# Expert groups 2 to 7 with the weights stationary and 256 tokens streamed, token weights turned into PSUM

## The diff under test

Groups 0 and 1 stay as they were. For groups 2 to 7 the weight blocks (128x128) are stationary and all 256 tokens are streamed, so gate and up come out with the inner columns on the partitions and the tokens along the row, in two spans (blocks 0 and 1, and block 2). The product needs no turning and is directly the stationary operand of the down matmuls. The host reorders the inner columns of a group, so that in each block of 128 the partitions 0 to 31 belong to its first expert, 32 to 63 to the second, and so on. ScalarE widens the token weights to 32 copies per expert, TensorE turns the two tiles of them into PSUM (`spread`), and VectorE multiplies the SiLU by them, then by up, in place in PSUM.

```diff
+            def blocks_of(g, k, n, dst):
+                a, b = SPANS[n]
+                for q in range(a, b):
+                    rows = slice(q * P, (q + 1) * P)
+                    for c in range(C):
+                        last = mm3(dst[:, q - a, :], gu_hi[g % ERING][:, c, k, rows], gu_lo[g % ERING][:, c, k, rows],
+                                   h2_hi[:, c, :], h2_lo[:, c, :], c == 0, c == C - 1, shared=True)
+                return last
...
+            def spread(g):
+
+                pe.wait_ge(widened, g - FIRST + 1)
+                if g < FIRST + 2:
+                    pe.wait_ge(hvlo_done, OLD - 1 + g - FIRST)
+                else:
+                    pe.wait_ge(silT_weighed, spans_of(g - 2))
+                for t in range(QT):
+                    last = nc.tensor.transpose(spread_of(g)[:, t * P:(t + 1) * P], w_wide[:, g % 2, t, :], id_f[:, :])
+                last.then_inc(spread_done, 1)
...
+            def down_turned(g):
+                pe.wait_ge(wlo_d, g + 1)
+                for t in range(QT):
+                    tok = slice(t * P, (t + 1) * P)
+                    for k in range(GK):
+                        if t == 0 and k in (0, SPANS[1][0]):
+                            pe.wait_ge(hTlo_done, spans_of(g - 1) + (1 if k == 0 else 2))
+                        last = mm3(PS[:, BK_OUT[t], 0:M], hT_hi[:, g % 2, k, tok], hT_lo[:, g % 2, k, tok],
+                                   d_hi[g % ERING][:, k, :], d_lo[g % ERING][:, k, :], False,
+                                   g == GROUPS - 1 and k == GK - 1, shared=True)
+                    last.then_inc(downT_done, 1)
+
+            gate_turned(FIRST)
+            turn_hv(2)
+            down(1)
+            up_turned(FIRST)
+            turn_hv(3)
+            down(2)
+            spread(FIRST)
+            gate_turned(FIRST + 1)
+            down(3)
+            spread(FIRST + 1)
+            up_turned(FIRST + 1)
+            for g in range(FIRST + 2, GROUPS):
+                down_turned(g - 2)
+                spread(g)
+                gate_turned(g)
+                up_turned(g)
+            for g in range(GROUPS - 2, GROUPS):
+                down_turned(g)
...
+            def silu_turned(g, n):
...
+                nc.scalar.activation(silT[:, a:b, :], gateT(n), ACT.Silu).then_inc(silT_done, 1)
...
+                copy(hT_hi[:, g % 2, a:b, :], upT(n)).then_inc(hThi_done, 1)
...
+                copy(w_wide[:, g % 2].rearrange("p t (e r) -> p t e r", e=GE),
+                     w_tok[:, :, g * GE:(g + 1) * GE].unsqueeze(3).to_broadcast([P, QT, GE, SHARE])).then_inc(widened, 1)
...
+            def weigh_silu(g, n):
+
+                a, b = SPANS[n]
+                dve.wait_ge(spread_done, g - FIRST + 1)
+                dve.wait_ge(silT_done, spans_of(g - 1) + n + 1)
+                nc.vector.tensor_tensor(silT[:, a:b, :], spread_of(g).unsqueeze(1).to_broadcast([P, b - a, Q]),
+                                        silT[:, a:b, :], ALU.mult).then_inc(silT_weighed, 1)
+
+            def times_up_turned(g, n):
...
+                nc.vector.tensor_tensor(upT(n), upT(n), silT[:, a:b, :], ALU.mult).then_inc(hT_done, 1)
+
+            def low_turned(g, n):
...
+                nc.vector.tensor_tensor(hT_lo[:, g % 2, a:b, :], upT(n), hT_hi[:, g % 2, a:b, :].bitcast(F32),
+                                        ALU.subtract).then_inc(hTlo_done, 1)
```

More of the change, by code:

```diff
@@ L37 @@
 SIL = 5
+FIRST = 2
+OLD = FIRST * QT
+SHARE = P // GE
+SPANS = [(0, 2), (2, GK)]
 HELD = 4
@@ L181, in build @@
         h2_lo = sb("h2_lo", [P, C, Q], F32R)
+        silT = sb("silT", [P, GK, Q])
+        w_wide = sb("w_wide", [P, 2, QT, P])
+        hT_hi = sb("hT_hi", [P, 2, GK, Q], F32R)
+        hT_lo = sb("hT_lo", [P, 2, GK, Q], F32R)
         PS = ctx.enter_context(nc.psum_tensor("PS", [P, 8, T], F32))
@@ L308, in build @@
         down_done = sem("down_done")
+        gateT_done = sem("gateT_done")
+        upT_done = sem("upT_done")
+        widened = sem("widened")
+        spread_done = sem("spread_done")
+        silT_done = sem("silT_done")
+        silT_weighed = sem("silT_weighed")
+        hT_done = sem("hT_done")
+        hThi_done = sem("hThi_done")
+        hTlo_done = sem("hTlo_done")
+        downT_done = sem("downT_done")
         out_ready = sem("out_ready")
@@ L339, in steps_of, with spans_of, gateT, upT @@
             return max(n for n, (gg, _) in enumerate(ORDER) if gg <= g) + 1 if g >= 0 else 0
+        def spans_of(g):
+            return len(SPANS) * (g - FIRST + 1) if g >= FIRST else 0
+        def gateT(n):
+            a, b = SPANS[n]
+            return PS[:, BK_GATE[n], 0:(b - a) * Q].rearrange("p (k q) -> p k q", q=Q)
+        def upT(n):
+            a, b = SPANS[n]
+            return PS[:, BK_UP[n], 0:(b - a) * Q].rearrange("p (k q) -> p k q", q=Q)
+        def spread_of(g):
+            return PS[:, BK_TURN[g % 2], 0:Q]
         def up_of(s):
@@ L752, in down @@
                     last = mm3(PS[:, BK_OUT[t], 0:M], hvT_hi[:, s % 2, rows], hvT_lo[:, s % 2, rows],
-                               d_hi[g % ERING][:, k, :], d_lo[g % ERING][:, k, :], g == 0 and k == 0,
-                               g == GROUPS - 1 and k == GK - 1)
+                               d_hi[g % ERING][:, k, :], d_lo[g % ERING][:, k, :], g == 0 and k == 0, False, shared=True)
                 last.then_inc(down_done, 1)
@@ L771, in _ @@
             gate_up(2, 1)
[L772 to L779, removed]
+            turn_hv(0)
+            gate_up(3, 0)
+            gate_up(3, 1)
+            turn_hv(1)
+            down(0)
+            def blocks_of(g, k, n, dst):
+                a, b = SPANS[n]
+                for q in range(a, b):
[4 more added lines that the diff above has]
+                return last
@@ new lines, in gate_turned, with up_turned @@
+            def gate_turned(g):
+                pe.wait_ge(wlo_gu, C * (g + 1))
+                for n in range(len(SPANS)):
+                    if g == FIRST:
+                        pe.wait_ge(sil_done, OLD - 1 + n)
+                    else:
+                        pe.wait_ge(silT_done, spans_of(g - 2) + n + 1)
+                    blocks_of(g, 0, n, gateT(n)).then_inc(gateT_done, 1)
+            def up_turned(g):
+                for n in range(len(SPANS)):
+                    if g == FIRST:
+                        pe.wait_ge(hv_done, OLD - 1 + n)
+                    else:
+                        pe.wait_ge(hTlo_done, spans_of(g - 2) + n + 1)
+                    blocks_of(g, 1, n, upT(n)).then_inc(upT_done, 1)
@@ L810, in split_gu @@
                     act.wait_ge(qk_done, H)
-                reach(act, u_done, steps_of(g - ERING))
+                if g < FIRST + ERING:
+                    reach(act, u_done, steps_of(g - ERING))
+                else:
+                    act.wait_ge(upT_done, spans_of(g - ERING))
                 copy(gu_hi[g % ERING][:, c], raw_gu[:, g % 2, c]).then_inc(whi_gu, 1)
@@ L815, in split_d @@
                 act.wait_ge(ld_d[g % 2], 16 * (g // 2 + 1))
-                reach(act, down_done, steps_of(g - ERING))
+                if g < FIRST + ERING:
+                    reach(act, down_done, steps_of(g - ERING))
+                else:
+                    act.wait_ge(downT_done, QT * (g - ERING - FIRST + 1))
                 copy(d_hi[g % ERING][:, :, :], raw_d[:, g % 2]).then_inc(whi_d, 1)
@@ L1003, in _, with high_turned, widen @@
             routing_silu(1)
[L1004 to L1011, removed]
+            def silu_turned(g, n):
+                a, b = SPANS[n]
+                act.wait_ge(gateT_done, spans_of(g - 1) + n + 1)
+                if g > FIRST:
+                    act.wait_ge(hT_done, spans_of(g - 2) + n + 1)
+                nc.scalar.activation(silT[:, a:b, :], gateT(n), ACT.Silu).then_inc(silT_done, 1)
+            def high_turned(g, n):
+                a, b = SPANS[n]
+                act.wait_ge(hT_done, spans_of(g - 1) + n + 1)
+                if g > FIRST + 1:
+                    act.wait_ge(downT_done, QT * (g - 2 - FIRST + 1))
+                copy(hT_hi[:, g % 2, a:b, :], upT(n)).then_inc(hThi_done, 1)
+            def widen(g):
+                act.wait_ge(weighed, QT)
+                reach(act, spread_done, g - 2 - FIRST + 1)
+                copy(w_wide[:, g % 2].rearrange("p t (e r) -> p t e r", e=GE),
+                     w_tok[:, :, g * GE:(g + 1) * GE].unsqueeze(3).to_broadcast([P, QT, GE, SHARE])).then_inc(widened, 1)
+            split_expert("d", 1, 0)
+            silu(2)
+            hv_high(0)
+            for c in range(C):
+                split_gu(3, c)
+            silu(3)
+            hv_high(1)
+            split_d(2)
+            for g in range(FIRST, GROUPS):
+                for n in range(len(SPANS)):
+                    silu_turned(g, n)
+                if g == FIRST:
+                    hv_high(2)
+                    widen(g)
+                if g + 1 < GROUPS:
+                    widen(g + 1)
```

(45 more changed lines are left out.)

## The program it belongs to

```python
x = hidden_states.reshape(-1, Hd)                      # Hd = 256
logits = x @ router_w.T
probs = jax.nn.softmax(logits.astype(jnp.float32), axis=-1)
rw, sel = jax.lax.top_k(probs, K)                      # K = 8
rw = rw / jnp.sum(rw, axis=-1, keepdims=True)

def body(acc, operand):
    e, wg, wu, wd = operand                            # (256, 96), (256, 96), (96, 256)
    w_e = jnp.sum(jnp.where(sel == e, rw, jnp.zeros_like(rw)), axis=-1)
    h = jax.nn.silu(x @ wg) * (x @ wu)
    return (acc + h @ wd * w_e[:, None], None)
```

## The kernel as it stood

| | before |
|---|---|
| median of 3 runs | 197.53 us (197.3 to 197.61) |
| the profiled execution's own time | 197.59 us |
| its span, slowest core | 195.6 us (cores 194.4 to 195.6) |
| granted TensorE clock | 0.999 to 1.0 on every core |
| busy: TensorE, VectorE, ScalarE, GpSimd | 96%, 68%, 69%, 67% of the span |

### Profiler output for the unedited kernel

The page is one execution under the profiler, slowest core; times in us unless marked ns, Lnnn a source line. Parts: engine busy times, 40 slices in busy tenths (PEclk is TensorE's granted clock), DMA queues, the critical chain, the costliest instruction groups (busy, mean ns, idle before and its releaser), DMA issues.

```text
span 195.6 us, 3676 instructions; the slowest of 8 cores (194.4 to 195.6 us)
## 1 busy us (share of the span) xinstructions
PE 187.7 (96%) x1192; PEld 168.0 (86%) x1192; DVE 133.5 (68%) x335; ACT 134.7 (69%) x296; POOL 131.6 (67%) x92
## 2 busy tenths in 40 slices
PE   7689999999999999999999999999999999999993
PEld 2348878898998898899999999997999999999992
DVE  2578998886769768667687778866893534425544
ACT  4076697998798999788779878847776566654230
POOL 0324279899889999996696975631499996694000
PEclk9999999999999999999999999999999999999999
DMA  6999960998202006107700110000026666110001
GB/s 125 278 292 319 335 204 5 231 292 287 103 0 107 3 0 170 51 0 164 267 3 0 9 73 3 0 0 3 2 50 210 235 233 242 27 58 0 3 0 54
DMA packets 6914, 21.70 MB, mean 111 GB/s; under 512 B 880, under 2 KB 1392, under 8 KB 6896
## 3 DMA queue, kind: packets, MB, share of 16 engines
q1 hardware_dynamic: 6896, 21.47, 35.5%
HBM read 21.20 MB, written 0.26 MB: 110 GB/s over the span
## 4 chain that ended last, share of the span: by engine, by line
PE 61%; POOL 13%; issue 7%; DVE 7%; ACT 6%; DMA 4%; SPq 1%; ACTq 0%; DVEq 0%; POOLq 0%
PE PS L461 17%; PE PS L463 15%; PE PS L462 15%; POOL rot_lo L1333 5%; PE PS L589 4%; DMA raw_qk<-wfirst 4%; POOL rot_f L1360 3%; PE PS L740 3%; PE PS L575 3%; POOL v_lo L1333 2%; POOL gu_lo L1333 2%; ACT rot_hi L784 1%; ACT prob L863 1%; DVE PS L1101 1%; DVE sinx L1093 1%
## 5 line engine op out<-in xcount | busy, mean ns | idle before, releaser
L1333 POOL TENSOR_TENSOR gu_lo<-raw_gu,gu_hi 128x768 fp32r<-128x768 f32 x16 | 29.7, 1870 | 7.0 <-ACT gu_hi L784 3.8
L1333 POOL TENSOR_TENSOR rot_lo<-rot_f,rot_hi 128x768 fp32r<-128x768 f32 (+1 forms) x15 | 26.6, 1771 | 11.7 <-ACT rot_hi L784 11.7
L1286 DVE SCALAR_TENSOR_TENSOR hv<-PS,w_tok,sil 128x96 f32<-128x96 f32 x64 | 15.8, 310 | 22.9 <-PE PS L463 22.8
L1360 POOL TENSOR_TENSOR rot_f<-cosx,sinx 128x768 f32<-128x768 f32 x14 | 25.8, 1846 | 0.3 <-DVE sinx L1094 0.3
L1101 DVE CUSTOM_DVE_ANT_0 PS<-PS,mask 128x512 f32<-128x512 f32 (+1 forms) x32 | 17.5, 576 | 12.0 <-PE PS L463 11.8
L1333 POOL TENSOR_TENSOR qk_lo<-raw_qk,qk_hi 128x512 fp32r<-128x512 f32 x16 | 20.6, 1289 | 6.3 <-ACT qk_hi L784 6.3
L863 ACT ACTIVATE prob<-PS,negmax 128x256 f32<-128x256 f32 (+1 forms) x31 | 17.7, 576 | 10.4 <-DVE negmax L1101 10.3
L1090 DVE TENSOR_TENSOR cosx<-PS,rope_sb 128x768 f32<-128x768 f32 x16 | 15.3, 956 | 8.7 <-PE PS L463 8.7
L461 PE MATMUL PS<-h_hi,qk_hi 128*128 128x256 f32 (+1 forms) x62 | 21.1, 340 | 0.2 <-POOL qk_lo L1333 0.2
L463 PE MATMUL PS<-h_hi,qk_lo 128*128 128x256 f32 (+1 forms) x62 | 20.8, 336 | 0.0
L462 PE MATMUL PS<-h_lo,qk_hi 128*128 128x256 f32 (+1 forms) x62 | 20.8, 335 | 0.0
(11 more groups left out here) (164 smaller groups left out, 559.7 us busy)
## 6 DMA issues: line engine op xcount, KB each, us to landing
raw_gu<-wgu SPq DMA_DIRECT2D x8, 768.0 KB, 7.2
raw_qk<-wqk SPq DMA_DIRECT2D x7, 512.0 KB, 4.7
raw_d<-wd SPq DMA_DIRECT2D x8, 384.0 KB, 4.8
raw_v<-wv SPq DMA_DIRECT2D x4, 512.0 KB, 9.6
raw_o<-wo SPq DMA_DIRECT2D x4, 512.0 KB, 9.5
xn<-x SPq DMA_DIRECT2D x2, 256.0 KB, 4.0
wcols_sb<-wcols SPq DMA_DIRECT2D x2, 256.0 KB, 6.4
raw_qk<-wfirst SPq DMA_DIRECT2D x2, 256.0 KB, 8.8
```

Source lines behind the costliest of these rows:

```text
L1286: last = nc.vector.scalar_tensor_tensor(hv[:, s % HV, cols], up[:, cols], w_tok[:, t, g * GE + e:g * GE + e + 1], sil[:, s % SIL, cols], A ...
L1333: return nc.gpsimd.tensor_tensor(dst, src, hi.bitcast(F32), ALU.subtract)
L1360: nc.gpsimd.tensor_tensor(rot_f[:, :], cosx[:, :], sinx[:, :], ALU.add).then_inc(rotated, 1)
```

## On the chip

Change in run time: -1.5%.

The changed kernel takes 194.5 us (median of 5 runs, 194.12 to 194.66), the kernel before 197.53 us (5 runs): a ratio of 0.9851, 95% interval 0.9834 to 0.9869, or 3.0 us less. The profiled execution's slowest core has a span of 192.6 us (cores 191.6 to 192.6), before 195.6 us (194.4 to 195.6). The granted clock is 0.997 to 1.0 on the cores, before 0.999 to 1.0.

A forecast was written before the change was run, and what follows sets the result against it. The prediction took TensorE's own time as the bound from token step 5 on. Its terms summed as 4.0 - 1.5 - 0.5 + 0.3 = 2.3 us less, giving 195.2 us, range 194.4 to 196.4.

The forecast's parts named there:

- What bounds the experts: From token step 5 on, TensorE's own time counts, not VectorE's or ScalarE's; gate and up matmuls have no idle time before them.
- Turnings removed: On TensorE in the expert groups, twelve turnings of values at 0.33 us each go away, 4.0 us less.
- Turnings added: On TensorE, six turnings of token weights, two transposes instead of three, 0.25 us each with the switch, add 1.5 us.
- Columns: Gate and up matmuls, 36 of 256 columns for 24 of 384: a group goes from 4.20 to 4.28 us, 0.5 us added.
- The end: Last down matmuls no longer wait 0.3 us for VectorE's low part; another group's down matmuls (2.1 us) lie ahead.
- The narrow place: Group 3's up matmuls wait for group 2's low parts; slack near zero, up to half a microsecond lost once.
- The way to slower: 216 gate and up matmuls at 0.14 us instead of 0.119 would add 4.5 us, about 199.7 us; chance of slower 0.05.

## Looking back

### Why the prediction was right

The kernel took 194.5 us where 195.2 was forecast, in a range of 194.4 to 196.4: the way and the mechanism were right, the gain of 2.3 us was too small, and the time lies only 0.1 us inside the range.

**What bounds the experts.** The forecast said that TensorE alone sets the time of expert groups 2 to 7, as the matmuls have no idle time before them. That held. A turning of values is three 128x128 transposes on TensorE. With the twelve turnings put back as work that nothing waits for, the changed kernel took 198.2 us, beside 197.21 us for the kernel before on the same chip and 194.27 us for the changed kernel by its ratio. The stretch from the first turning of values to the end of the span grew from 50.86 to 54.65 us, by 3.79 us. That the turnings are gone is the main cause of the measured gain: the product comes out of the up matmuls in the form in which the down matmuls want it, and 3.8 to 4.0 us of turnings leave an engine that was never idle.

**Turnings removed.** Twelve at 0.33 us, 4.0 us, was the forecast. It measured 3.8 us with all of them put back, and 0.33 us for a single one by the distances of the matmuls around it.

**Turnings added.** Six turnings of token weights were put at 0.25 us each, 1.5 us, with a part for the switch between kinds of matmul. There is no such part: one, two and three transposes cost 0.11, 0.21 and 0.33 us between the matmuls around them. The one was measured in the kernel before with one transpose left of each turning. The six cost 1.3 us by distances, and by the run that left four of them out 1.4 us.

**Columns.** 24 matmuls of 384 columns a group became 36 of 256. The forecast had 0.08 us more a group. In the traces the 18 gate matmuls of group 2 take 2.14 us (145.69 to 147.83), and the twelve gate and up matmuls of one step 2.11 us before (145.88 to 147.99), so the difference is twice 0.03, or 0.06 to 0.07 us a group, 0.4 us in all. First two rows of the kernel after, then two of the kernel before:

```profile
145.69 0.28 PE L497 MATMUL PS<-h_hi,gu_hi 128*128 128x256 f32 x1
147.83 0.27 PE L776 MATMUL PS<-id_f,hv 128*128 128x128 f32 x1
```

```profile
145.88 0.34 PE L461 MATMUL PS<-gu_hi,h_hi 128*128 128x384 f32 x1
147.99 0.49 PE L740 MATMUL PS<-id_f,hv 128*128 128x128 f32 x3
```

This term was read from the two traces and not tested by a run of its own. Both shapes come out, in ns, at their columns divided by 2.4 plus 12 to 15 (0.119 and 0.175 us), and half as many matmuls again pay that constant. The Trainium skill, TensorE: Matmul & The Clock Gate, Back-to-back issue gap, gives N/2.4 + 2.5 ns for a warm isolated matmul of N columns. That is 109 and 162.5 ns, and an estimate from it is that the narrower form costs 0.03 us a group. The traces, with a weight load for every matmul, show the larger constant and 0.06 to 0.07 us, and they decide.

**The end.** This is the term that was mis-sized: a gain of 0.3 us for the wait of the last down matmuls. These are rows of TensorE in the kernel before:

```profile
186.53 0.49 PE L740 MATMUL PS<-id_f,hv 128*128 128x128 f32 x3
...
187.93 0.49 PE L740 MATMUL PS<-id_f,hv 128*128 128x128 f32 x3
...
189.48 0.49 PE L740 MATMUL PS<-id_f,hv 128*128 128x128 f32 x3
...
190.76 0.28 PE L463 MATMUL PS<-d_hi,hvT_lo 128*128 128x256 f32 x1
191.15 0.39 PE L461 MATMUL PS<-d_hi,hvT_hi 128*128 128x256 f32 x1
191.37 0.28 PE L462 MATMUL PS<-d_lo,hvT_hi 128*128 128x256 f32 x1
```

The last down matmuls started 0.27 us late (at 191.15, where 190.76 + 0.12 = 190.88), the matmul behind the wait took 0.1 us longer to be followed (0.22 us), and one turning earlier another 0.15 us were lost (1.55 us from turning to turning instead of 1.40): 0.5 us together. In the changed kernel nothing waits there, since the down matmuls of group 6 cover the 2.2 us that the last product needs on VectorE and ScalarE. With these matmuls moved ahead of the up matmuls the stretch was 1.63 us longer, 1.5 of it idle.

The sum by distances is 3.96 - 1.26 - 0.42 + 0.52 = 2.8 us, by the runs with turnings put back and left out 3.79 - 1.38 - 0.42 + 0.52 = 2.5 us; the stretch itself gives 2.69. The distance from group to group agrees: it fell from 7.00 to 6.63 us: six times 0.37 are 2.2 us, and the end's 0.5 us makes 2.7. The forecast of 2.3 us is short by 0.1 to 0.25 us for the turnings added, by 0.2 us for the end and by about 0.1 us for the columns. The rest up to the 3.0 us between the medians was not traced to the change: 0.15 us lie ahead of the experts, and some tenths are within the scatter of executions; the forecast did not have them.

**The narrow place.** The forecast gave the up matmuls of group 3, which wait for the low parts of group 2, a slack near zero and allowed half a microsecond for it. The slack was indeed small, about 0.15 us, and nothing was lost. VectorE's weighing of group 2 could start only behind its turned weights, as these rows of VectorE in the kernel after show (releaser in brackets), and its two low passes started at 155.49.

```profile
153.19 1.02 DVE L1470 TENSOR_TENSOR silT<-PS,silT 128x512 f32<-128x512 f32 x2 [0.21 <-PE PS L847]
154.13 1.02 DVE L1477 TENSOR_TENSOR PS<-PS,silT 128x512 f32<-128x512 f32 x2
155.49 1.02 DVE L1482 TENSOR_TENSOR hT_lo<-PS,hT_hi 128x512 fp32r<-128x512 f32 x2 [0.33 <-ACT hT_hi L884]
```

The first of the two is done at 155.49 + 0.69 = 156.2 us; the up matmuls of group 3 start at 156.34, without a wait. The six passes of VectorE come to 3.3 us by their mean durations, in a group of 6.63 us; the forecast said some 3.4, and the rate that it went by, 548 ns for 384 columns, gives 3.3.

**The way to slower.** The forecast's way to a slower kernel was that gate and up matmuls of 256 columns, with new weights each time, take 0.14 us. They took 0.119, as the down matmuls do, though a weight load is shown as 0.188 us: it overlaps the matmuls.

### What to carry to other kernels

Where an engine is never idle, each instruction on it costs its distance to the next, and one that nothing waits for costs the same: here 0.11 us for a float32 transpose of 128x128, by the run with one transpose in place of three and by the twelve turnings put back, 3.79 us for 36. Before turning the result of a matmul, look whether swapping the stationary and the streamed operand gives it turned already; what that costs is a scalar per row that becomes one per column (here a widened copy, turned by two transposes a group and multiplied in a pass of its own) and 0.4 us in all for the narrower matmuls. Work that is taken away may also have covered a wait behind it: when the kernel before ran with one transpose in place of three, some 0.4 of the 2.5 us saved came back as waits at the end, where no other matmuls were left to fill in.

### What the hardware showed besides

One operation of VectorE, which the change left as it was, took four and a half times as long. It is part of preparing the output gate, has both tensor inputs in SBUF, and took 0.426 us in the kernel before, after GpSimd had finished its work. In the changed kernel GpSimd's last low part falls on it. First VectorE, then GpSimd, on core 1 of the kernel after:

```profile
180.25 0.29 DVE L1271 TENSOR_SCALAR gsign<-gate 128x256 f32<-128x256 f32 x1
180.57 1.95 DVE L1275 SCALAR_TENSOR_TENSOR gate<-gsign,gate 128x256 f32<-128x256 f32 x1
182.55 0.43 DVE L1279 SCALAR_TENSOR_TENSOR gate<-gate,gsign 128x256 f32<-128x256 f32 x1
```

```profile
175.52 1.84 POOL L1508 TENSOR_TENSOR d_lo<-raw_d,d_hi 128x768 fp32r<-128x768 f32 x1
180.36 1.87 POOL L1508 TENSOR_TENSOR d_lo<-raw_d,d_hi 128x768 fp32r<-128x768 f32 x1 [3.00 <-ACT d_hi L884]
```

It starts 0.2 us after GpSimd's operation and ends 0.3 us after it; the next one of the same kind, with GpSimd idle, takes 0.43 us. All eight cores show it (1.94 or 1.95 us). VectorE's passes with one input in PSUM ran beside GpSimd at their usual length: those of group 6's weighing started at 176.50, while GpSimd's operation from 175.52 was running, and the two took 1.02 us, as group 7's did with GpSimd idle at 183.16. The Trainium skill, GPSIMD Engine Reference, Specifications, says that GpSimd's SBUF interfaces are shared with VectorE, and that VectorE's instructions with two SBUF inputs contend for them. The trace agrees, with 1.95 against 0.43 us, but no run here separated that cause from others. It cost nothing here, because VectorE's next pass had to wait 0.19 us for ScalarE anyway.
